# Attention block with three softmaxes and top-k selection: weights folded ahead of the rows, mask applied in the copy from PSUM, selection in groups of 2, 2, 4, 4, 2, 2 tiles

**Trace summary.** The page is one execution under the profiler, slowest core; times in us unless marked ns, Lnnn a source line. Parts: engine busy times, 40 slices in busy tenths (PEclk is TensorE's granted clock), DMA queues, the critical chain, the costliest instruction groups (busy, mean ns, idle before and its releaser), DMA issues.

```text
span 196.5 us, 3787 instructions
## 1 busy us (share of the span) xinstructions
PE 174.1 (89%) x1067; PEld 129.1 (66%) x1067; DVE 150.9 (77%) x521; ACT 142.9 (73%) x294; POOL 107.1 (55%) x205
## 2 busy tenths in 40 slices
PE   6599998859854998989599779999999999999995
PEld 6335554415332446866287379797786999999994
DVE  3474899986799799699998968498998948966301
ACT  2154299696999195999879595978979879666840
POOL 2767587887758677686059872554433821130400
PEclk9999999987999589999999969999999999999999
DMA  4620000000000000000000000000000000000100
GB/s 134 180 88 2 3 2 0 0 2 2 0 0 0 5 0 2 0 5 15 13 0 5 15 0 13 3 2 13 17 17 0 2 17 2 13 17 2 42 17 27
DMA packets 6538, 3.30 MB, mean 17 GB/s; under 512 B 880, under 2 KB 6512, under 8 KB 6512
## 3 DMA queue, kind: packets, MB, share of 16 engines
q1 hardware_dynamic: 6512, 3.02, 5.3%
HBM read 1.97 MB, written 1.05 MB: 15 GB/s over the span
## 4 chain that ended last, share of the span: by engine, by line
PE 52%; DVE 16%; POOL 13%; issue 10%; ACT 6%; DMA 1%; ACTq 0%; DVEq 0%; POOLq 0%
PE work L708 15%; PE work L694 8%; PE work L646 7%; PE work L692 7%; PE work L661 4%; PE score L610 4%; PE work L562 3%; ACT sg_skip L767 3%; PE work L540 2%; POOL nslope L457 2%; POOL nthr L470 2%; DVE scores L904 2%; POOL thr_tmp L455 2%; DMA x_in<-L_attn_x_dram 1%; POOL hid L519 1%
## 5 line engine op out<-in xcount | busy, mean ns | idle before, releaser
L767 ACT ACTIVATE sg_skip<-scores,nthr 128x1024 bf16<-128x1024 f32 x32 | 36.6, 1147 | 7.5 <-POOL nthr_off L464 7.1
L798 ACT ACTIVATE pT<-work 128x512 f32<-128x512 f32 (+1 forms) x48 | 23.6, 524 | 14.9 <-PE work L694 8.4
L708 PE MATMUL work<-vo,pT 128*128 128x128 f32 x256 | 32.0, 279 | 0.0
L692 PE MATMUL work<-ident,p_sparse 128*128 128x128 f32 x128 | 28.2, 277 | 4.1 <-ACT up_sb L812 2.9
L610 PE MATMUL score<-kT,qT 128*128 128x512 f32 x64 | 30.3, 596 | 0.5 <-DVE scores L904 0.5
L708 PEld LDWEIGHTS work<-vo,pT 128*128 128x128 f32 x256 | 30.7, 197 | 0.0
L694 PE MATMUL work<-ratio_diag,p_causal 128*128 128x128 f32 x144 | 25.3, 277 | 0.0
L482 POOL TENSOR_SCALAR ratio<-zinv,zsum 128x2 f32<-128x2 f32 x16 | 4.5, 280 | 37.9 <-DVE zinv L1039 37.8
L904 DVE TENSOR_SCALAR_CACHE_REDUCE scores<-score 128x512 f32<-128x512 f32 (+3 forms) x44 | 22.2, 540 | 3.7 <-PE score L610 3.5
L694 PEld LDWEIGHTS work<-ratio_diag,p_causal 128*128 128x128 f32 x144 | 21.9, 192 | 0.9 <-issue 0.9
L1002 DVE SCALAR_TENSOR_TENSOR p_sparse<-scores,tau 128x1024 f32<-128x1024 f32 x16 | 20.0, 1289 | 2.4 <-issue 2.4
(11 more groups left out here) (141 smaller groups left out, 373.1 us busy)
## 6 DMA issues: line engine op xcount, KB each, us to landing
x_in<-L_attn_x_dram SPq DMA_DIRECT2D x4, 256.0 KB, 3.8
out_dram<-x_in SPq DMA_DIRECT2D x16, 64.0 KB, 1.5
wi_gate<-L_ffn_w_gate_dram SPq DMA_DIRECT2D x1, 192.0 KB, 2.7
wi_up<-L_ffn_w_up_dram SPq DMA_DIRECT2D x1, 192.0 KB, 2.8
wi_down<-L_ffn_w_down_dram SPq DMA_DIRECT2D x1, 192.0 KB, 2.8
w_in<-L_attn_Wk_dram SPq DMA_DIRECT2D x1, 64.0 KB, 2.9
w_in<-L_attn_Wq_dram SPq DMA_DIRECT2D x1, 64.0 KB, 2.7
w_in<-L_attn_Wv_dram SPq DMA_DIRECT2D x1, 64.0 KB, 1.9
```

What stands on the lines that cost most here:

```text
L692: last = mm(dst, p_sparse[:, t % 4, keys], ident[:], start=True, stop=not shared, is_transpose=True)
L708: last = mm(bank("attend", t)[:, 0:D], pT[:, t % 2, k * P:(k + 1) * P], v, start=(k == TB), stop=(k == TB - 1))
L767: a_(dst, scores[:, t % XR, :], ACT.Sign, bias=nthr[:, r, row_tile(t):row_tile(t) + 1], scale=1.0, accum_out=signs[:, r, row_tile(t):row_t ...
L798: a_(pT[:, t % 2, n * CT * P:n * CT * P + w], bank("turn", t, n)[:, 0:w], ACT.Copy).then_inc(drain_sem("turn", t, n), 1)
```

**Timings so far.**

| quantity | value |
|---|---|
| time, median of 3 | 198.7 us (198.45 to 198.87) |
| profiled execution: time, span | 198.24 us, 196.5 us |
| PE (TensorE) busy | 174.1 us, 89% |
| DVE (VectorE) busy | 150.9 us, 77% |
| ACT (ScalarE) busy | 142.9 us, 73% |
| POOL (GpSimd) busy | 107.1 us, 55% |
| mean granted TensorE clock | 0.965 of full speed |
| chain that ended last | PE 52%, DVE 16%, POOL 13%, issue 10%, ACT 6% |

**Reference program.**

```python
xn = layernorm(x)
Q = xn @ Wq + bq;  K = xn @ Wk + bk;  V = xn @ Wv + bv
raw = einsum('bqd,bkd->bqk', Q, K) * scale
w_attn = softmax(where(causal, -inf, raw)) @ V
Kc = K.reshape(b, s // 4, 4, d).mean(axis=2)       # Vc the same from V
c_attn = softmax(einsum('bqd,bkd->bqk', Q, Kc) * scale) @ Vc
top_vals, top_idx = top_k(raw, 64)                 # of 1024 keys a row
sparse = zeros_like(raw).at[bi, si, top_idx].set(top_vals)
s_attn = softmax(sparse) @ V
attn = ((w_attn + c_attn + s_attn) / 3) @ Wo + bo
gate = xn @ (w_gate / 127).T;  up = xn @ (w_up / 127).T
ffn = (silu(gate) * up) @ (w_down / 127).T
out = x + attn + ffn
```

**Change tried.**

- Query and key weights, with their biases, are multiplied once (`w_fold,0`); scores are `u · x1`, where `x1` is the normalized input plus one and `u` the projection of `x1` by the product. The constant one carries the biases, since a normalized row sums to zero. V and Wo are folded in the same way (`w_fold,1`). `Q`, `K` and `V` are gone, and two of the three moment products.
- Six weights come transposed from the host, so `ffn_weights` is gone.
- The causal mask is added in a copy of the diagonal block from PSUM to columns of its own; the row in SBUF is stored rotated, so that the diagonal block comes first, and the masked one behind it. `mask` is gone, and the masked copy is part of `evac`.
- The layer norm and the first threshold keep only the power on GpSimd; the rest of their arithmetic is on VectorE.
- Scores are made and copied in separate halves, the attention product is in three parts, and the selection is done for groups of 2, 2, 4, 4, 2 and 2 tiles. All orders and bank assignments are new.

```diff
+GROUPS = (2, 2, 4, 4, 2, 2)
+STORE_ORDER = (0, 1, 2, 3, 4, 5, 6, 7, 8, 9, 10, 11, 12, 13, 14, 15)
...
+warm_up w_fold,1@0 xnT,0@1 w_fold,0@2 u,0@3 vo,0@4 raw,0,0 xnT,1@0 moment,0@2 raw,0,1 cq,0@1 u,1@3 raw,1,1
+raw_comp,0 muvar,0@4 raw,1,0 xnT,2@0 raw_comp,1 raw,2,1 raw,2,0 raw,3,1 vo,1@2 cq,1@1 raw,3,0 raw,4,1
+muvar,1@3 raw,4,0 raw_comp,2 raw,5,1 up,0,0@4 raw_comp,3 gate,0,0@0 raw,5,0 xnT,3@1 up,0,1@3 gate,0,1@2
...
-        XR = 7
-        CR = 7
+        XR, CR, SR, PR, CAR, GM = 7, 5, 5, 5, 3, max(GROUPS)
...
-        scores = sb("scores", [P, XR, S])
+        scores = sb("scores", [P, XR, S + P])
...
+        def cut_of(t):
+            return row_tile(t) % TB * P
...
+            def ln_pow(c):
                 pool.wait_ge(stats_ready, c + 1)
                 if c == 0:
                     pool.wait_ge(const_ready, 1)
-                chain(g.tensor_scalar(v, mv[:, c * CT:(c + 1) * CT, 1], EPS, None, ALU.add))
-                chain(g.tensor_tensor(r, v, half_pow[:, 0, :], ALU.pow))
...
+                g.tensor_tensor(rstd[:, c * CT:(c + 1) * CT], ln_tmp[:, 0, :], half_pow[:, 0, :],
+                                ALU.pow).then_inc(rstd_ready, 1)
+            def dev_pow(c):
                 await_drain(pool, "muvar", c)
-                chain(g.tensor_scalar(dev, mu_var[:, ts, 1], 1e-30, None, ALU.max))
-                chain(g.tensor_tensor(dev, dev, half_pow[:, 1, :], ALU.pow))
...
+                g.tensor_tensor(dev[:, 1, :], dev[:, 0, :], half_pow[:, 1, :], ALU.pow).then_inc(dev_ready, 1)
...
+            def compress(c):
+                pool.wait_ge(x1_ready, c + 1)
+                quads = x1T[:, c * CW:(c + 1) * CW].rearrange("p (n r) -> p n r", r=COMP)
                 chain(g.tensor_tensor(comp_tmp[:, :, :], quads[:, :, 0:2], quads[:, :, 2:4], ALU.add))
-                g.tensor_tensor(dst[:, c * P:(c + 1) * P], comp_tmp[:, :, 0], comp_tmp[:, :, 1],
-                                ALU.add).then_inc(ready, 1)
-                pool.wait_ge(ready, c + 1)
...
+                g.tensor_tensor(xcT[:, c * P:(c + 1) * P], comp_tmp[:, :, 0], comp_tmp[:, :, 1],
+                                ALU.add).then_inc(xc_ready, 1)
+                pool.wait_ge(xc_ready, c + 1)
...
+                src, dst = ((wi_gate, wT_gate), (wi_up, wT_up), (wi_down, wT_down))[n]
+                g.tensor_scalar(dst[:], src[:], DEQUANT, 0.5 if n == 2 else 1.0, ALU.mult,
+                                ALU.mult).then_inc(w_float, 1)
...
+            def w_fold(n):
+                acquire(pe, "w_fold", n)
+                pe.wait_ge(w_aug_ready, 3)
+                if n == 1:
+                    pe.wait_ge(wvo_loaded, 16)
+                lhsT, rhs = (w_aug[:, 0, :], w_aug[:, 1, :]) if n == 0 else (w_aug[:, 2, :], w_in[:, 3, :])
+                mm(bank("w_fold", n)[:, 0:D], lhsT, rhs, start=True, stop=True).then_inc(fill_sem("w_fold", n), 1)
...
+            def u(c):
+                acquire(pe, "u", c)
+                await_drain(pe, "w_fold", 0)
+                pe.wait_ge(x1_ready, c + 1)
+                mm(bank("u", c)[:, :], w_qk[:, :], x1T[:, c * CW:(c + 1) * CW], start=True,
+                   stop=True).then_inc(fill_sem("u", c), 1)
...
+            def raw(t, h):
+                first = t // TB * S + h * HALF
+                pe.wait_ge(x1_ready, first // CW + 1)
+                if t >= 1:
+                    pe.wait_ge(half_drained[h], t)
+                mm(score_bank[h][:, :], query(t), x1T[:, first:first + HALF], start=True,
+                   stop=True).then_inc(half_filled[h], 1)
+            def raw_comp(t):
+                b = t // TB
                 if t >= 1:
                     pe.wait_ge(comp_drained, t)
-                pe.wait_ge(kc_ready, (b + 1) * CB)
-                mm(comp_bank[:, 0:SC], q, kcT[:, b * SC:(b + 1) * SC], start=True, stop=True).then_inc(comp_filled, 1)
...
-            def ffn_weights(n):
-                w = (wf_gate, wf_up, wf_down)[n]
-                acquire(pe, "ffn_weights", n)
...
+            def attend_part(t, n):
                 b = t // TB
-                acquire(pe, "attend", t)
-                for c in range(b * CB, (b + 1) * CB):
-                    await_drain(pe, "vo", c)
-                await_drain(pe, "vco", b)
...
+                if n == 2:
+                    await_drain(pe, "vco", b)
+                else:
+                    await_drain(pe, "vo", b * CB + n)
+                await_drain(pe, "turn", t, n)
...
+            def w_fold(n):
+                await_fill(act, "w_fold", n)
+                dst, scale = ((w_qk, SCALE / D ** 2), (w_vo, 1.0 / (3.0 * D)))[n]
+                a_(dst[:, :], bank("w_fold", n)[:, 0:D], ACT.Copy, scale=scale).then_inc(drain_sem("w_fold", n), 1)
+            def x1T_(c):
+                await_fill(act, "xnT", c)
+                if c == 0:
+                    act.wait_ge(const_ready, 1)
+                a_(x1T[:, c * CW:(c + 1) * CW], bank("xnT", c)[:, :], ACT.Identity, bias=ones[:, 0:1],
+                   accum_out=ksum[:, c:c + 1]).then_inc(x1_ready, 1)
...
+            def w_aug_():
+                dve.wait_ge(w_loaded, 16 * 6)
+                chain(v.tensor_reduce(w_rest[:, 0, :], w_in[:, 0:3, :], AX_X, ALU.add))
+                chain(v.tensor_tensor(w_rest[:, 1, :], b_in[:, :], w_rest[:, 0, :], ALU.subtract))
+                for i in range(3):
+                    v.tensor_scalar(w_aug[:, i, :], w_in[:, i, :], float(D), w_rest[:, 1, i:i + 1], ALU.mult,
+                                    ALU.add).then_inc(w_aug_ready, 1)
...
+            def guess(c):
+                n = CHUNKS.index(c)
+                ts = slice(c * CT, (c + 1) * CT)
+                dve.wait_ge(dev_ready, n + 1)
+                await_drain(dve, "muvar", c)
+                for r in range(2):
+                    v.tensor_scalar(nslope[:, r, ts], dev[:, 1, :], -per_count * STEPS[r] / 2, None, ALU.mult)
+                v.scalar_tensor_tensor(out=nthr_off[:, 0, ts], in0=dev[:, 1, :],
+                                       scalar=-z_top - per_count * STEPS[0] * MID, in1=mu_var[:, ts, 0], op0=ALU.mult,
+                                       op1=ALU.subtract)
+                v.scalar_tensor_tensor(out=nthr[:, 0, ts], in0=dev[:, 1, :], scalar=-z_top, in1=mu_var[:, ts, 0],
+                                       op0=ALU.mult, op1=ALU.subtract).then_inc(thr_ready[0], 1)
+            def evac(t, h):
+                r, cut = row_tile(t), cut_of(t)
+                row = scores[:, t % XR, :]
 
                 if t >= XR:
+                    dve.wait_ge(sparse_ready, t - XR + 1)
                     dve.wait_ge(exp_causal, t - XR + 1)
-                cut, done = r % TB * P, set()
+                dve.wait_ge(half_filled[h], t + 1)
                 for n, (a, b) in enumerate(pieces(t)):
-                    h = a // HALF
-                    if h not in done:
-                        done.add(h)
-                        dve.wait_ge(half_filled[h], t + 1)
-                    ins = v.tensor_scalar(scores[:, t % XR, a:b], score_bank[h][:, a - h * HALF:b - h * HALF], 0.0,
+                    if a // HALF != h:
+                        continue
+                    at = (a - cut) % S
+                    ins = v.tensor_scalar(row[:, at:at + b - a], score_bank[h][:, a - h * HALF:b - h * HALF], 0.0,
                                           None, ALU.add, ALU.max, accum_out=maxes[:, r, 1 + n:2 + n])
+                    if a <= cut < b:
+                        d = cut - h * HALF
+                        if t == 0:
+                            dve.wait_ge(ident_ready, 2)
+                        ins = v.tensor_tensor_reduce(out=row[:, S:S + P], in0=score_bank[h][:, d:d + P],
+                                                     in1=causal[:, :], scale=1.0, scalar=MASKED, op0=ALU.add,
+                                                     op1=ALU.max, accum_out=maxes[:, r, 0:1])
                     if b in (HALF, S):
                         ins.then_inc(half_drained[h], 1)
+            def evac_comp(t):
+                r = row_tile(t)
                 if t >= CR:
                     dve.wait_ge(exp_comp, t - CR + 1)
                 dve.wait_ge(comp_filled, t + 1)
                 v.tensor_scalar(comp[:, t % CR, :], comp_bank[:, 0:SC], -1.0 / COMP, None, ALU.mult, ALU.min,
                                 accum_out=nmax[:, r, 1:2]).then_inc(comp_drained, 1)
+            def norms(t):
+                r = row_tile(t)
+                n_causal = sum(b <= cut_of(t) for a, b in pieces(t))
+                dve.wait_ge(half_drained[0], t + 1)
+                dve.wait_ge(half_drained[1], t + 1)
+                v.tensor_reduce(nmax[:, r, 0:1], maxes[:, r, 0:1 + n_causal], AX_X, ALU.max, negate=True)
+                v.tensor_reduce(nmax[:, r, 2:3], maxes[:, r, 1:5], AX_X, ALU.max, negate=True).then_inc(nmax_ready, 1)
...
+            def sides(p):
+                ts, last = group_rows(p), group(p)[-1] + 1
```

(100 more changed lines are left out.)

589 lines of the change are left out of this document (259 added, 330 removed).

**After the run.** The edit saved 8.5% of the run time.

The changed kernel takes 181.51 us (median of 4, 180.55 to 181.57), the kernel before 198.57 us beside it (196.86 to 198.87). The ratio is 0.9146, with a 95% interval of 0.9086 to 0.9206: faster by 17 us. A ratio takes from each of its two kernels only the executions within 1.5% of the fastest, while a time is the median of all, so the two need not match.

A forecast was written before the change was run, and what follows sets the result against it. The prediction took TensorE as the bound behind 140 us, and ahead of that a serial way through scores, first threshold and counts. It summed 198.7 - 9 - 3 + 0.3 = 187.0 us, range 181.5 to 193.5.

The forecast's parts named there:

- four terms: Parts of the forecast sum: TensorE work 9 us off, earlier start 3 off, VectorE 0, groups of four 0.3 us added.
- two terms that did not come as argued: TensorE's removed work, counted as 9 us, and the shorter start up to the first count, counted as 3 us.
- a third that was put at nothing: VectorE a little freer by masked copy and earlier norms, taken back by the threshold's small arithmetic: 0 us.
- TensorE's work falls by 9.7 us, and 9 of it show.: TensorE: fewer projections take off 8.0 us, weight transposes some 1.7; most counted since TensorE is full at the end: 9.
- The first count comes 5 us earlier, and 3 us of it show.: Start: projections, moments and another chunk's layer norm leave the way to the first count; some 5 us earlier, 3 counted.
- The masked copy and the rest of VectorE count 0.: VectorE: masked copy and earlier norms free it a little, the threshold's small arithmetic takes that back; 0 us.
- Groups of four cost 0.3 us.: Selection: groups of four finish later than pairs and hold more of the seven score rows; cost 0.3 us.
- The strongest way to be slower, a drained ring of rows, 200.5 us.: Two groups of four drain the score rows; TensorE lacks work 2 x 6.9 = 13.7 us, about 200.5 us; slower 0.06.
- the bound named for the end: Behind 140 us TensorE bounds the kernel: busy 29.84 of 30 us, then 24.12 of 26.5.
- The layer norm wedged into GpSimd's chain: Another chunk's layer norm, wedged into the threshold's GpSimd chain, leaves the way to the first count; part of some 5 us.

**Why the time came within the forecast range, though for other reasons than forecast.**

The kernel went from 198.6 to 181.5 us, ratio 0.9146 (0.9086 to 0.9206). The forecast was 187.0 us in a range of 181.5 to 193.5: direction right, gain too small by 5.5 us. Of its four terms none was right as it was argued. That the time still fell within the range, 0.01 us from its edge, is luck: 12 us were counted for two terms that did not come as argued, while 11.5 us hang on a third that was put at nothing.

The main cause, as far as the runs show it: the masked block of each tile is there as soon as its scores are, so that the causal exponential need not come behind the tile's selection, and the new orders of the engines use that freedom to keep all three of them full in the middle. Neither half, as it was tried, does it alone. With the masked block made behind the sparse copies again and the causal exponentials behind the sparse ones, and all else as changed, the kernel took 193.0 us, 11.5 of the 17 us back. With the masked copy and the folding, but the old orders, it took 195.4 us. With the new orders and the folding, but a late mask, pairs and layer norm and threshold on GpSimd, it took 194.1 us. From 60 to 140 us TensorE's idle time fell from 9.3 to 0.7 us, and the time from the first to the last of the 16 sparse copies on VectorE (the short copy of a tile's selected scores) from 134.7 to 115.6 us, while the tail behind the last went only from 16.3 to 15.2. The variants were timed in other sets than the changed kernel; the kernel before took 196.3 to 197.3 us in those, by which the gain would be 15 to 16 us and not 17.

- **TensorE's work falls by 9.7 us, and 9 of it show.** The count was right: projection matmuls fell from 24 records (12.0 us) to 8 (4.5 us), the nine transposes went. The step to the time was wrong. All but little of this work lay ahead of 60 us, where TensorE already idled 10.5 us. The folding alone on the old orders took 196.4 us, ratio 0.989 (0.980 to 0.999), so about 2 us less than before. TensorE's busy time fell by only 3.8 us there, and its idle time rose from 22.4 to 24.7 us: the records that were left took longer (a projection 925 ns, and 608 before), at a mean granted clock of 0.938 to 0.955 in all executions, against 0.957 to 1.00 before. Putting the 16 records of projections back into the changed kernel, most of them ahead of 60 us, cost 3.6 us; putting 6.9 us of the same kind behind 143 us cost 6.6. So the bound named for the end was right, and work taken from the start was priced as if it had been taken from the end.
- **The first count comes 5 us earlier, and 3 us of it show.** Wrong: the first sign count starts at 24.6 us before and 24.5 us after, and the second threshold follows at 27.1 before and 25.9 after. The projections are gone from the way, but the folded weights need all six weight and bias loads: the last bias lands at 6.3 us and VectorE makes the augmented weights until 7.8. The layer norm wedged into GpSimd's chain, taken for a delay of the first count, stood ahead of the second threshold (27.08 us) and not of the first count; in the changed kernel the layer norm of another chunk stands on VectorE from 19.45 to 21.64 us, and that is ahead of the first count. TensorE idles 12.2 us instead of 10.5 in the first 60, 4.8 of it in one wait for VectorE's first selection, up to 46 us.
- **The masked copy and the rest of VectorE count 0.** This is the step that failed most. By busy time it was right: VectorE's work fell from 150.9 to 148.2 us. But a dependence was removed, not work, and a sum of busy times cannot price that. Undoing it on the new orders cost 11.5 us, of which 3.5 come with the place of the exponentials in ScalarE's order alone. TensorE idled 7.0 us more then, and its same records took 6.0 us longer at a lower granted clock.
- **Groups of four cost 0.3 us.** Wrong in sign, as far as it can be told: done as pairs, the kernel took 183.3 us, 1.8 more (0.6 to 2.0 more at like granted clock), with VectorE busy 2.7 us longer.
- **The strongest way to be slower, a drained ring of rows, 200.5 us.** It did not come. Between 60 and 140 us TensorE idled 0.7 us.

A gain that no term had is the clock. The 48 records of the gate and up products, untouched by the change, took 29.0 us before and 24.7 after. Before, TensorE waited 2.8 us for VectorE ahead of 64 us, and from 60 to 70 us its granted clock was 0.67; an up record took 1088 ns there, and 596 in the mean of the changed kernel. I take it for a part of the denser middle and not for a cause beside it; no run parts the two. The score products went the other way, from 30.3 to 33.7 us, and mostly not by the clock: from 60 to 140 us 32 of them took 16.4 us at a granted clock of 1.00, where before 28 took 13.2 us at 0.94. Their halves now mostly come as runs of two records and not of four, and the sum counts a run of two as 1.02 us though the next record starts 0.86 us behind its start, so a good part of that rise is in the counting. The Trainium skill, "TensorE: Matmul & The Clock Gate", Part 1, gives the array two rates, 1.2 GHz when it has idled and 2.4 GHz when it is kept busy; the row from 60 to 70 us, with its 1088 ns behind a wait of 2.8 us, agrees.

Open is how the 11.5 us of the late mask divide by themselves. The run with a late mask also put all masks of a group behind up to four sparse copies of 1.28 us, where the kernel before had two, and a late mask with an order tuned for it was not tried, so the 11.5 us are what the dependence costs under orders made without it, and not what it costs at best. In the kernel before, ScalarE has no wait for a mask from 95 to 170 us. That the dependence held that kernel back through its orders is argued, not shown. The layer norm and threshold on VectorE were only undone together with other parts; their sum of 12.6 us leaves them little (11.5 and 1.8 us are already the other two). How much a tuned order alone could win on the kernel before is not shown.

**What to carry to other kernels.**

Price removed work by the stage it stands in: where the bound engine was full, 6.9 us of records cost 6.6; mostly in a stage where it idled 12.2 of 60 us, the same records cost 3.6. Where several engines are each 70 to 90% busy in fixed orders, look for the dependence that fixes the order, such as an in-place mask that must wait for another reader of the same row, and ask what could be placed into the gaps if it went; then change the dependence and the order together, since either alone may measure as little. Find the pace-making instruction of the loop and read its first and last start in each trace: that tells whether start, pace or tail has changed.

**What the runs showed of the hardware.**

- The same kernel differs from one execution to the next, and largely with its granted clock: the kernel before took 194.1 to 195.1 us at a mean clock of 1.00 and 198.5 to 199.4 at 0.957, with 195.2 to 197.8 at 0.982 between. Nothing in the program differs between them.
- Less TensorE work in a stretch that is already sparse can go with a lower clock. With the folding alone (25 matmul records fewer, the remaining stages in their old order) every one of ten executions had a mean granted clock of 0.938 to 0.955, under all 13 of the kernel before (0.957 to 1.00). The eight projections that were left took 925 ns each, and the 24 before 608. The changed kernel, with TensorE full from 60 us on, had 0.971 to 0.981.
- The signs on ScalarE and the sparse copies on VectorE kept their durations in every kernel (medians of 1.14 and 1.28 us for 128x1024), so the differences of pace are not in these two; they are in waits, order and TensorE's clock.
